# Layer 0's attention: a ring of four score banks, and row maxima in 512-key pieces through a ring of three banks

## What was changed

The scores go through four banks (three from tile 492 on), and every remaining row is computed as two pieces of 512 keys, each in one bank, through a ring of three banks (4 to 6). A piece stands right behind a score and, where there is one, in the other half of TensorE's rows. A piece's place is set by an even pace that ends at tile 463. The maxima of the two pieces of a row go to two tiles (`maxes`, `other`), which one more VectorE instruction for each block folds together ahead of the turn. The output matmuls of the first half of the queries, two items of two banks before, are four items of one bank.

```diff
-ITEM_AT = (0, 2)
-THIRD_ROW_AT = (116, 220, 324)
+PIECES_TO = 463
-OUT_TILES = {0: 476, 2: 480}
-S_RING, P_RING = 3, 8
+OUT_TILES = {0: 474, 1: 476, 2: 478, 3: 480}
+SHRINK_AT = 492
+P_RING = 8
+ITEM_RING = 3
...
+def score_bank(at):
+
+    return at % 4 if at < SHRINK_AT else at % 3
+
+
+SCORE_FREE = [max((i + 1 for i in range(max(0, at - 4), at) if score_bank(i) == score_bank(at)), default=0) for at in range(NB * PER_BLOCK)]
...
     rows = [row for b in range(NB) for row in rows_of(b)][PRE_ROWS:]
-    halves = [[row for row in rows if row[3] // 2 == half] for half in range(2)]
...
+    halves = [[("piece", b, qt, (h, kc)) for _, b, qt, h in rows if h // 2 == half for kc in range(NCH)] for half in range(2)]
+    left = {b: NCH * sum(row[1] == b for row in rows) for b in range(NB)}
+    total, first = NCH * len(rows), HG * SLOTS_FROM
+    seq, turned, gap, done = [], 1, 0, 0
+    at = first
     while halves[0] or halves[1] or turned < NB:
...
+        half = 1 if at % HG < 2 else 0
+        ahead = [bool(pieces) and pieces[0][1] < turned + 2 for pieces in halves]
+        due = done * (PIECES_TO - first) < total * (at - first + 1)
+        if ahead[1 - half] and (not ahead[half] or len(halves[1 - half]) > len(halves[half]) + NCH):
+            half = 1 - half
+        if ahead[half] and due:
+            piece = halves[half].pop(0)
+            left[piece[1]] -= 1
+            done += 1
+            gap = gap + 1 if turned < NB and left[turned] == 0 and piece[1] != turned else 0
+            seq.append((at, piece))
+        elif turned < NB and left[turned] == 0:
+            gap += 1
+        if turned < NB and left[turned] == 0 and gap >= 2 and at % HG == HG - 1:
+            seq.append((at, ("turn", turned, None, None)))
+            turned, gap = turned + 1, 0
+        at += 1
...
-FOLDS = -(-PRE_ROWS // NX)
-FOLD_BEFORE = {TURN_AT[b] - 1: b for b in range(FOLDS)}
...
+FOLD_BEFORE = {max(ROWS_BY[b], TURN_AT[b] - 1): b for b in range(NB)}
...
-                    act.activation(prob[at % P_RING], bank(at % S_RING), ACT.Exp, scale=SCALE).then_inc(p_ready, 1)
+                    act.activation(prob[at % P_RING], bank(score_bank(at)), ACT.Exp, scale=SCALE).then_inc(p_ready, 1)
...
-                return bank(6 + j % 2) if j < PRE else bank(3 + 2 * ((j - PRE) % 2), 2)
+                return bank(6 + j % 2) if j < PRE else bank(4 + (j - PRE) % ITEM_RING)
...
+                    dve.wait_ge(item_done, ROWS_BY[f])
+                    dve.tensor_tensor(maxes[f % 2][:, :], maxes[f % 2][:, :], other[f % 2], ALU.max).then_inc(folded, 1)
...
-                elif kind == "row":
-                    dve.tensor_reduce(maxes[b % 2][:, h * TPC + a:h * TPC + a + 1], src, AX_X, ALU.max).then_inc(item_done, 1)
...
+                elif j == PRE + 2:
                     pe.wait_ge(item_done, PRE)
                 else:
-                    pe.wait_ge(item_done, j - 1)
+                    pe.wait_ge(item_done, j - ITEM_RING + 1)
...
-                    pe.wait_ge(p_ready, at - S_RING + 1)
+                    pe.wait_ge(p_ready, SCORE_FREE[at])
...
-                pe.matmul(bank(at % S_RING), k_slot[r:r + HALF, kt * P:(kt + 1) * P].bitcast(F32R),
+                pe.matmul(bank(score_bank(at)), k_slot[r:r + HALF, kt * P:(kt + 1) * P].bitcast(F32R),
```

More of the change, by code:

```diff
@@ L98 @@
 PRE = len(AHEAD_ITEMS)
+def score_bank(at):
+    return at % 4 if at < SHRINK_AT else at % 3
+SCORE_FREE = [max((i + 1 for i in range(max(0, at - 4), at) if score_bank(i) == score_bank(at)), default=0) for at in range(NB * PER_BLOCK)]
 def attention_items():
     rows = [row for b in range(NB) for row in rows_of(b)][PRE_ROWS:]
-    halves = [[row for row in rows if row[3] // 2 == half] for half in range(2)]
-    left = {b: sum(row[1] == b for row in rows) for b in range(NB)}
-    seq, turned, gap = [], 1, 0
@@ L107, in attention_items @@
-    at = HG * SLOTS_FROM
-    while halves[0] or halves[1] or turned < NB:
[L109 to L128, removed]
+    halves = [[("piece", b, qt, (h, kc)) for _, b, qt, h in rows if h // 2 == half for kc in range(NCH)] for half in range(2)]
@@ L1168, in item_bank @@
                 kind, c, a, _ = ALL_ITEMS[j]
-                if j == len(ITEMS):
-                    return bank(3)
                 if kind == "heads":
@@ L1218, in item @@
                 else:
[L1219 to L1222, removed]
+                    t, n = b * TPC + a, 2 if b else 1
+                    dve.wait_ge(biased, t + n)
+                    o = acc[:, t:t + n, :]
+                    dve.tensor_tensor(o, o, src.rearrange("p (t d) -> p t d", t=n), ALU.add).then_inc(item_done, 1)
             def place(i):
@@ L1515, in output_part @@
                     pe.wait_ge(xo_ready, KC + KC - 1)
+                    pe.wait_ge(p_ready, SHRINK_AT)
                 output(bank(3 + t), (NCH - 1) * TPC + t, 0, KC - 1)
@@ L1553, in item @@
                                      k_max[r:r + HALF, kc * CH:(kc + 1) * CH].bitcast(F32R), start=True, stop=True, tile_position=(r, 0))
[L1554 to L1559, removed]
                 elif kind == "turn":
                     pe.wait_ge(item_done, ROWS_BY[b])
-                    if b < FOLDS:
-                        pe.wait_ge(folded, b + 1)
+                    pe.wait_ge(folded, b + 1)
                     last = pe.transpose(dst[0:NX, 0:P], maxes[b % 2][:, :], ident[:, :])
@@ L1579, in item @@
                         pe.wait_ge(item_done, last_of("back", 1) + 1)
-                    for t in range(2):
+                    for t in range(2 if b else 1):
                         last = output(dst[:, t * CH:(t + 1) * CH], b * TPC + a + t, 0 if j < len(POS) else KC - 1, KC)
@@ L1635, in scores @@
                     pe.wait_ge(prod_done, STEPS)
-                elif at == 2:
-                    pe.wait_ge(y_evac, TPC + 1)
+                elif at < 4:
+                    pe.wait_ge(y_evac, TPC + at - 1)
                 else:
-                    pe.wait_ge(p_ready, at - S_RING + 1)
+                    pe.wait_ge(p_ready, SCORE_FREE[at])
                 r = row0(h)
-                pe.matmul(bank(at % S_RING), k_slot[r:r + HALF, kt * P:(kt + 1) * P].bitcast(F32R),
+                pe.matmul(bank(score_bank(at)), k_slot[r:r + HALF, kt * P:(kt + 1) * P].bitcast(F32R),
                           q_slot[n][r:r + HALF, c, h % 2, :].bitcast(F32R), start=True, stop=True,
```

## The program it belongs to

```python
B, N, D, H, d_h = 2, 1024, 512, 32, 16
xn = layernorm(x)
Q = (xn @ Wq + bq).reshape(B, N, H, d_h)
K = xn @ Wk + bk          # one key head, shared by the 32 query heads
V = xn @ Wv + bv
attn = softmax(einsum('bnhd,bkd->bhnk', Q, K) / sqrt(d_h))
out = einsum('bhnk,bkd->bnhd', attn, V).reshape(B, N, D)
x = x + out @ Wo + bo + (silu(xn @ Wg) * (xn @ Wu)) @ Wd
# layer 1: layernorm, causal attention with 8 key heads on 32 query heads,
# and a base matmul with a top-2 router over 8 LoRA experts
```

## Baseline

| | |
|---|---|
| runs, us | 790.5, 859.63, 794.9 (median 794.9) |
| the profiled execution's own time, us | 789.82 |
| its span on the slowest core (core 0), us | 787.9 |
| spans of the eight cores, us | 770.0 to 787.9 |
| TensorE busy, of the span | 741.7 us, 94% |
| VectorE busy | 508.8 us, 65% |
| ScalarE busy | 409.3 us, 52% |
| chain that ended last, by engine | TensorE 84%, VectorE 5% |
| 320 to 360 us: TensorE, VectorE, ScalarE busy, us of 40 | 39.45, 34.93, 32.07, granted clock 1.00 |

### Its profile

The page is one execution under the profiler, slowest core; times in us unless marked ns, Lnnn a source line. Parts: engine busy times, 40 slices in busy tenths (PEclk is TensorE's granted clock), DMA queues, the critical chain, the costliest instruction groups (busy, mean ns, idle before and its releaser), DMA issues.

```text
span 787.9 us, 11031 instructions; the slowest of 8 cores (770.0 to 787.9 us)
## 1 busy us (share of the span) xinstructions
PE 741.7 (94%) x4168; PEld 414.6 (53%) x4168; DVE 508.8 (65%) x718; ACT 409.3 (52%) x774; POOL 140.9 (18%) x118
## 2 busy tenths in 40 slices
PE   3999999999999999999999999999998989989997
PEld 2777777767777433434344433444444455555454
DVE  5432445765566878888888888788743057864632
ACT  2551222221221778878878887677663443144544
POOL 3251534342543202000000100110001021220000
PEclk9999999999999999999999999999998899975899
DMA  8569755555220610000000000000000033520000
GB/s 211 139 181 201 163 134 134 131 133 135 81 80 14 180 48 9 9 9 8 8 3 8 9 9 9 9 9 7 4 9 0 1 138 90 147 42 8 8 6 34
DMA packets 51961, 50.37 MB, mean 64 GB/s; under 512 B 9588, under 2 KB 36612, under 8 KB 51908
## 3 DMA queue, kind: packets, MB, share of 16 engines
q1 hardware_dynamic: 51636, 49.29, 24.9%
q10 hardware_dynamic: 272, 0.37, 0.1%
HBM read 39.27 MB, written 6.95 MB: 59 GB/s over the span
## 4 chain that ended last, share of the span: by engine, by line
PE 84%; DVE 5%; issue 3%; DMA 3%; SPq 2%; ACT 2%; POOL 0%; ACTq 0%; DVEq 0%
PE ps L1641 18%; PE ps L1721 15%; PE ps L1437 10%; PE ps L1438 9%; PE ps L1439 9%; PE ps L1558 5%; PE ps L1817 3%; PE ps L1781 2%; PE ps L1798 2%; PE ps L1552 2%; DVE buffer L1199 1%; DMA buffer<-in_wgu 1%; PE ps L1501 1%; PE ps L1706 1%; PE ps L1676 1%
## 5 line engine op out<-in xcount | busy, mean ns | idle before, releaser
L1020 ACT ACTIVATE buffer<-ps 128x512 f32<-128x512 f32 x512 | 268.4, 603 | 106.3 <-PE ps L1641 105.9
L1199 DVE TENSOR_REDUCE buffer<-ps 128x1 f32<-128x1024 f32 x220 | 259.6, 1219 | 43.5 <-PE ps L1558 43.5
L1641 PE MATMUL ps<-buffer 64*128 64x512 f32 x512 | 189.0, 460 | 3.6 <-ACT buffer L1020 2.0
L1641 PEld LDWEIGHTS ps<-buffer 64*128 64x128 f32 x512 | 83.9, 189 | 161.1 <-ACT buffer L1020 129.8
L787 POOL TENSOR_TENSOR buffer<-buffer 128x512 fp32r<-128x512 f32 (+5 forms) x57 | 101.7, 1801 | 276.9 <-ACT buffer L898 120.1
L1558 PE MATMUL ps<-buffer 64*128 64x512 f32 x440 | 144.7, 442 | 1.1 <-DVE buffer L1199 1.1
L1437 PE MATMUL ps<-buffer 128*128 128x512 f32 (+2 forms) x336 | 137.3, 408 | 5.1 <-POOL buffer L787 3.4
L1721 PE MATMUL ps<-buffer 128*17 128x512 f32 x1024 | 138.7, 614 | 1.0
L1438 PE MATMUL ps<-buffer 128*128 128x512 f32 (+2 forms) x336 | 132.0, 393 | 0.0
L1439 PE MATMUL ps<-buffer 128*128 128x512 f32 (+2 forms) x336 | 131.6, 392 | 0.0
L1437 PEld LDWEIGHTS ps<-buffer 128*128 128x128 f32 (+2 forms) x336 | 62.5, 186 | 30.7 <-issue 10.7
(11 more groups left out here) (147 smaller groups left out, 543.3 us busy)
## 6 DMA issues: line engine op xcount, KB each, us to landing
buffer<-in_wgu SPq DMA_DIRECT2D x40, 256.0 KB, 5.1
buffer<-qparts SPq DMA_DIRECT2D x72, 128.0 KB, 5.2
buffer<-in_wdn SPq DMA_DIRECT2D x20, 256.0 KB, 3.0
qparts<-buffer SPq DMA_DIRECT2D x16, 256.0 KB
buffer<-in_x SPq DMA_DIRECT2D x8, 256.0 KB, 6.1
buffer<-buffer SPq DMA_DIRECT2D x59, 32.0 KB, 2.5
buffer<-kparts SPq DMA_DIRECT2D x10, 128.0 KB, 3.2
buffer<-buffer SPq DMA_DIRECT2D x78, 4.0 KB
```

The costliest lines, as they stand in the source:

```text
L1020: act.activation(prob[at % P_RING], bank(at % S_RING), ACT.Exp, scale=SCALE).then_inc(p_ready, 1)
L1199: dve.tensor_reduce(maxes[b % 2][:, h * TPC + a:h * TPC + a + 1], src, AX_X, ALU.max).then_inc(item_done, 1)
L1641: pe.matmul(bank(at % S_RING), k_slot[r:r + HALF, kt * P:(kt + 1) * P].bitcast(F32R), q_slot[n][r:r + HALF, c, h % 2, :].bitcast(F32R), st ...
```

## Timing with the edit

The changed kernel takes 813.49 us (median of 10 runs, lowest 810.28), the kernel before 791.03 us in the same comparison (10 runs, lowest 787.32). The ratio is 1.03, with a 95% interval of 1.026 to 1.034: 3% slower, where 2% faster was forecast. Of both kernels some executions are slower, with a lower granted clock on one die or both; the ratio, and the single times under the experiments, are of the others.

A forecast was written before the change was run, and what follows sets the result against it. A loop of waits bounds layer-0 attention, no engine being saturated; VectorE would then set the pace. Its list of 282 us against 299 gains 17: 791 - 17 = 774, plus a few us for blocking, 777 us; range 767 to 793.

The forecast's parts named there:

- Back to back, a second piece adds 0.61 us: Layer-0 attention, VectorE: a second 512-key piece adds 1.29 - 0.68 = 0.61 us, so 440 pieces need 268 us.
- VectorE then sets the pace, near 2.45 us a cycle: Layer-0 attention: VectorE's reductions, not TensorE or ScalarE, set each four-tile cycle, near 2.45 us against 2.60 us before.
- the gain of 17 us: Layer-0 attention: 115 cycles carrying rows take 299 us now, VectorE's new list 282 us; the difference is gained.
- Three one-bank pieces hold 1.8 us of its work, over the 1.05 us of values: Layer-0 attention: three banks of pieces hold 1.8 us of VectorE work, more than the 1.05 us in which values run.
- Turns, some folds and four small products take 14 us of VectorE, and turns and banks that block TensorE's list a few us more: Layer-0 attention: 15 turns of about 0.6 us, folds and products add 14 us to VectorE; TensorE blocking moves 774 to 777.
- TensorE should not bind, at 2.2 us a cycle: Layer-0 attention: four matmul pairs and the values, with switches, take TensorE an estimated 2.2 us a cycle, so it doesn't bind.
- The slower case, in which each piece costs 0.68 us: Layer-0 attention: reductions each wait for their own matmul, 313 us against 299, about 806 us; chance of slower 0.08.
- The tail behind the last piece and layer 1 stay as they are: After the last piece of the layer-0 attention, and in layer 1: no change in time.

## Looking back

### Why the prediction was wrong

The forecast was 777 us, 2% faster than before; measured were 813.49 us against 791.03, 3% slower.

**Main cause.** The loss lies in the layer-0 attention, in the stretch of 112 cycles of four tiles that carry the maxima: 329.6 us against 305.9. Most of it comes from the new fold, the one small VectorE instruction a block that joins the maxima of the two pieces of each row, and not through its work of 0.16 us. It was placed one to four reductions behind the last piece that it needs, and the turn behind it in TensorE's ordered list waits for it, so that scores, pieces and values all stand still: cycles with a turn took 3.86 us instead of 2.6 to 2.8. And one fold, which reads two SBUF operands, was held for 3.88 us until a GpSimd instruction of 4.50 us ended; TensorE's granted clock was 0.50 behind that wait, so the next two cycles were longer too. With the folds moved right behind their blocks' last pieces, and that GpSimd instruction moved out of a fold's way, and nothing else changed, the stretch fell from 329.6 to 315.7 us: 13.9 of the 23.7 us. Of these, 7.6 us are in the 12 other cycles with a turn and 6.0 us in the cycle of the held fold and the two behind it (sums of medians of the cores). With the folds taken out altogether the stretch was 313.4 us, and the cycles with a turn took 3.10 to 3.14 us.

**The rest.** With the folds moved, each turn also in the place of a piece instead of on top of four, and four banks for pieces and three for scores, the stretch was 311.0 us. Of its remaining 5.1 us, 4.4 are in three cycles, that of one fold held by GpSimd and the two behind it; that kernel had left GpSimd's instruction where it was. Four banks for pieces alone, with folds and turns as in the changed kernel, brought 1.6 us. How the 9.8 us that are left once the folds are moved split between the turn as a fifth item of its cycle and the plain cycle of 2.72 us (four scores, four pieces) was not measured by itself. Counted by cycles, turns still cost 0.4 to 0.7 us each where they come on top of four pieces, and the plain cycles' extra 0.13 us, about 77 times, is 10 us, of which 11 short cycles of 2.11 us (three pieces) give back 5.

**Point by point.**

- *Back to back, a second piece adds 0.61 us.* Right: four took 2.48 us in the changed kernel, and with the values shortened nine took 5.47 us, 0.60 us each.
- *"VectorE then sets the pace, near 2.45 us a cycle."* This step failed, and the gain of 17 us went with it. VectorE was idle 0.23 us in every plain cycle, as before, and the cycle was 2.72 us. Before the change, a ring of three score banks closed the loop: fourth score behind the first exponential, then the values, 2.59 us. The change gave the scores a fourth bank and the maxima a ring of three with four pieces a cycle, so the same loop closed through VectorE: fourth piece behind the first reduction, then the values, 2.72 us. With three banks for scores and four for pieces it was 2.60 us again; with three for pieces and the values cut to 64 columns, 2.39 us at a granted clock of 1.00.
- *"Three one-bank pieces hold 1.8 us of its work, over the 1.05 us of values."* The term that was mis-sized. What VectorE has to bridge, from the start of the fourth piece to the next reduction, is 0.42 + 0.98 + 0.56 = 1.96 us: the change from pieces to values, the values, and the next piece's own way into its bank. The 1.73 us in hand fell short by 0.23 us.
- *Turns, some folds and four small products take 14 us of VectorE, and turns and banks that block TensorE's list a few us more.* This term failed too: it counted the folds and turns as VectorE's work, 0.16 us for a fold and 0.27 + 0.28 us for a turn, and left only part of "a few us" for the waits. Their cost was the time that TensorE stood waiting at them: 14.0 us at 11 turns within 290 us on core 0, in waits for the fold alone, 4.6 of them at the fold that GpSimd held. For that hold there was no term at all; it was most of the 6.0 us lost in its cycle and the two behind it.
- *TensorE should not bind, at 2.2 us a cycle.* Not contradicted, and not shown: cycles of three pieces took 2.11 us, and no cycle of four ran at TensorE's own pace.
- *The slower case, in which each piece costs 0.68 us.* The kernel did get slower, and past that case's 806 us (its own terms, 791 + 14, give 805), but not in that way: the reductions ran back to back, at 0.60 to 0.61 us.
- *The tail behind the last piece and layer 1 stay as they are.* Right for the 15 cycles behind: 63.3 us against 63.6. The 23.7 us of the stretch leave no loss for layer 1.

### What to carry to other kernels

In this kernel a ring had to cover the time from the start of the item in its last slot to the first result of the next round, with everything that stands between them in TensorE's list (1.96 us, against 1.73 of work in hand). Where engines run ordered lists, look for that span before moving a bank from one ring to another: the loop moves with it, and a count of busy time doesn't show it. Put a small instruction that another engine's list waits for right behind what it needs, not just ahead of its reader. And look at what the other engines run at that moment: here a VectorE instruction with two SBUF operands was held until the GpSimd instruction that it met had ended, 4.39 us in the longest case.

### What the runs showed of the hardware that was not expected

- A VectorE tensor_tensor on 128 x 16 elements in SBUF, 0.16 us as a rule, took 3.88 us on all eight cores beside a GpSimd tensor_tensor of 4.50 us and ended within 0.03 us of it; moved apart, it took 0.17 us. Reductions of VectorE that read PSUM ran beside the same GpSimd instruction undisturbed (1.22 us for 1024 columns). Another fold of the changed kernel, at 446.29 us on core 0, took 0.83 us beside four GpSimd casts of 1.04 us each and ended at 447.12, within 0.02 us of the third; its cycle took 4.53 us.
- With the values cut to 64 columns the granted clock of the attention went to and fro between 0.50 and 1.00 (1.2 and 2.4 GHz). Its mean from 320 to 360 us was 0.79 with TensorE under way in 37.01 of those 40 us; the changed kernel had 1.00 there, with TensorE under way in 36.30. At 0.50 the plain cycles took 2.68 us instead of 2.39, so a part of the gain that the shortened values could show was lost to the clock.

```profile
320.00:360.00 40.00, 37.01 (x256) 20.55 (x254) 38.02 (x68) 33.17 (x67) 0.00 (x0) 0.79 0.04 9
```

```profile
320.00:360.00 40.00, 36.30 (x229) 14.06 (x226) 34.85 (x61) 30.07 (x59) 0.00 (x0) 1.00 0.02 5
```

The two rows are core 0's busy times of 320 to 360 us, of the kernel with short values and of the changed kernel (TensorE, its loads, VectorE, ScalarE, GpSimd, then the granted clock, the DMA share and GB/s).
